# GRU input sums of 24 steps kept in memory and put back into PSUM, and the last 24 steps done in whole gates

### What is the reference?

```python
def lstm(x, h, c, Wx, Wh, b):            # per step
    i, f, o, g = split(x @ Wx + b + h @ Wh)
    c = sigmoid(f) * c + sigmoid(i) * tanh(g)
    h = sigmoid(o) * tanh(c)

def gru(x, h, ...):                      # per step t
    z = sigmoid([x, h] @ Wz + bz)
    r = sigmoid([x, h] @ Wr + br)
    cand = tanh([x, r * h] @ Wh + bh)
    h_new = (1 - z) * h + z * cand       # the output of the step
    h = tanh(h_new @ Wp + bp) if (t + 1) % 4 == 0 and t < T - 1 else h_new

x = x + lstm(x); out = x + gru(x)
```

### Which lines change?

- For steps 0 to 23 the input products of R, Z and C are closed as sums of their own (`last` true). VectorE adds their two slots and the bias slot into `kept`, a ring of 4 in SBUF; ScalarE copies each into a fourth slot of the bank, and the state products then overwrite slots 1 and 2. A gate is now the sum of slots 1 to 3.
- Each kept block (128 x 384 fp32) is also stored in device memory, and for steps 64 to 87 brought back by DMA instead of being computed: the tail has no input products and no split of inputs on GpSimd.
- `HALVED = GRU_STEPS`: no step is done in halves any more. The tail runs whole gates of 128 columns.
- The slots of a bank are laid out slot by slot instead of tile by tile.
- `GRU_ROUGH` is 12 instead of 8, and input products are never rough.
- The multiplication of the state by 0.5 (`h_half`) is gone; the scale of the piece for C's state product takes it over.

```diff
-GRU_ROUGH = 8
+GRU_ROUGH = 12
+KEPT = 3 * COLS
+KEPT_RING = 4
...
+        def slots(b):
+            return ps[:, b, :].rearrange("p (k m s) -> p k m s", k=4, m=N)
+        def fast_slots(k, g, tiles, halved):
+            return slots(fast_bank(g, tiles.start, halved))[:, k:k + 3, tiles, :]
+        def fast_slot(k, g, tiles, halved):
+            return slots(fast_bank(g, tiles.start, halved))[:, k, tiles, :]
+        def kept_input(q):
+            return q < GRU_WARM or q >= L
+        def kept_index(q):
+            return q if q < L else GRU_WARM + q - L
...
-        HALVED = L
+        HALVED = GRU_STEPS
...
+            for q in range(GRU_WARM):
+                sp.wait_ge(kept_made, 3 * (q + 1))
+                if q:
+                    sp.wait_ge(kept_stored, 16 * q)
+                sp.dma_start(kept_store[:, q * KEPT:(q + 1) * KEPT],
+                             kept[:, q % KEPT_RING].rearrange("p g n s -> p (g n s)")).then_inc(kept_stored, 16)
+            sp.wait_ge(kept_stored, 16 * GRU_WARM)
+
+            def bring_back(n):
+                sp.wait_ge(c_kept, 2 * (GRU_WARM + n - KEPT_RING + 1))
+                sp.dma_start(kept[:, n % KEPT_RING].rearrange("p g n s -> p (g n s)"),
+                             kept_store[:, n * KEPT:(n + 1) * KEPT]).then_inc(kept_back[n % KEPT_RING], 16)
...
             def gru_product(g, q, piece, state, first, last, ready=None, made=None):
                 halved = q >= HALVED
-                return product(lambda m: bank(fast_bank(g, m, halved))[:, m], TWO_BANKS if halved and g != Z_ else ONE_BANK,
-                               piece, state, first, last, q < GRU_ROUGH, ready, made)
+                return product(lambda m: slots(fast_bank(g, m, halved))[:, 1:3, m, :], TWO_BANKS if halved and g != Z_ else ONE_BANK,
+                               piece, state, first, last, q < GRU_ROUGH and not first, ready, made)
...
-                ins = gru_product(g, q, gru_x(g), x1_parts[:, q % 2], True, False)
-                if g == C_:
-                    ins.then_inc(x1_used, 1)
+                ins = gru_product(g, q, gru_x(g), x1_parts[:, q % 2], True, kept_input(q))
+                ins.then_inc(x1_mm, 1)
+
+            def gru_input(g, q):
+                if kept_input(q):
+                    back_in, of_each = {R_: (r_kept, 2), Z_: (z_kept, 1), C_: (c_kept, 2)}[g]
+                    pe.wait_ge(back_in, of_each * (kept_index(q) + 1))
...
-                gru_product(R_, q, gru_h(R_), state, False, True, ready, r_mm)
-                gru_product(Z_, q, gru_h(Z_), state, False, True).then_inc(z_mm, 1)
+                gru_input(R_, q)
+                gru_product(R_, q, gru_h(R_), state, kept_input(q), True, ready, r_mm)
+                gru_input(Z_, q)
+                gru_product(Z_, q, gru_h(Z_), state, kept_input(q), True).then_inc(z_mm, 1)
...
             for q in range(L - 1, GRU_STEPS):
                 gru_rz(q)
-                if q >= HALVED:
-                    gru_x_products(C_, q)
                 gru_c(q)
-                more = q + 1 < GRU_STEPS
-                if more:
-                    gru_x_products(R_, q + 1)
                 if gru_prop(q):
                     gru_p(q)
-                if more:
-                    gru_x_products(Z_, q + 1)
...
+            def put_back(g, q):
+                n = kept_index(q)
+                if q < L:
+                    act.wait_ge(kept_made, 3 * q + 1 + g)
+                else:
+                    act.wait_ge(kept_back[(q - L) % KEPT_RING], 16 * ((q - L) // KEPT_RING + 1))
+                taken, of_each, done = {R_: (r_sum, 2, r_kept), Z_: (z_sum, 1, z_kept), C_: (c_sum, 2, c_kept)}[g]
+                if q:
+                    act.wait_ge(taken, of_each * q)
+                halved = q >= HALVED
+                for tiles in pieces_of(g, halved):
+                    nc.scalar.copy(fast_slot(3, g, tiles, halved),
+                                   kept[:, n % KEPT_RING, g, tiles]).then_inc(done, of_each // len(pieces_of(g, halved)))
...
+                if kept_input(j):
+                    for g in (R_, Z_, C_):
+                        put_back(g, j)
             for q in range(L - 1, GRU_STEPS):
+                more = L <= q + 1 < GRU_STEPS
                 gru_gate(R_, q, back_half[:, 1:2])
+                if more:
+                    put_back(R_, q + 1)
                 gru_z(q)
                 gru_gate(C_, q, back[:, 1:2])
+                if more:
+                    put_back(Z_, q + 1)
+                    put_back(C_, q + 1)
...
-            split_x1(L)
             for q in range(L - 1, GRU_STEPS):
                 make_keep(q)
-                if q >= L and q + 1 < GRU_STEPS:
-                    split_x1(q + 1)
                 make_out(q)
...
+            def fast_total(dst, three, done, by=1):
+                v.tensor_reduce(out=dst, in_=three.rearrange("p k m s -> p m s k"), axis=AX.X, op=ALU.add).then_inc(done, by)
...
-            def gru_half(q):
-                if q % CHUNK:
-                    dve.wait_ge(g_ready, 2 * q)
-                else:
-                    dve.wait_ge(prop_made, q // CHUNK + 1)
-                v.tensor_scalar(h_half[:], gru_before(q), 0.5, None, ALU.mult).then_inc(g_half, 1)
...
+            def keep_inputs(q):
+                if q >= KEPT_RING:
+                    dve.wait_ge(kept_stored, 16 * (q - KEPT_RING + 1))
+                if q >= KEPT_RING:
+                    dve.wait_ge(c_kept, 2 * (q - KEPT_RING + 1))
+                for g in (R_, Z_, C_):
+                    dve.wait_ge(x1_mm, 3 * q + 1 + g)
+                    fast_total(kept[:, q % KEPT_RING, g], fast_slots(0, g, WHOLE[0], False), kept_made)
...
+                if kept_input(j):
+                    keep_inputs(j)
```

More of the change, by code:

```diff
@@ L52, with segments_kernel @@
 TOLERANCE = 2.0 ** -20
-def segments_kernel(nc, x, h0, weights, biases, x1_store, out):
+def segments_kernel(nc, x, h0, weights, biases, x1_store, kept_store, out):
     T = x.shape[1] // N
@@ L97, in segments_kernel @@
         h_end = sb("h_end", [P, N, SEGS])
-        h_half = sb("h_half", [P, N, SEGS])
+        kept = sb("kept", [P, KEPT_RING, 3, N, SEGS])
         rh = sb("rh", [P, N, SEGS])
@@ L130, in segments_kernel @@
         state_back = sb("state_back", [P, 1])
-        weight_scale = sb("weight_scale", [P, 2])
+        weight_scale = sb("weight_scale", [P, 3])
         weight_back = sb("weight_back", [P, 2])
@@ L149, in segments_kernel @@
             sem(f"l_{n}") for n in ("gate_mm", "gate_sum", "gate_tanh", "uv_made", "c_made", "c_tanh", "o_made", "x1_made"))
-        x1_split, x1_ready, x1_used, g_high, g_ready, g_half = (
-            sem(f"g_{n}") for n in ("x1_split", "x1_ready", "x1_used", "high", "ready", "half"))
+        x1_split, x1_ready, x1_used, g_high, g_ready = (
+            sem(f"g_{n}") for n in ("x1_split", "x1_ready", "x1_used", "high", "ready"))
         r_mm, z_mm, c_mm, p_mm, r_sum, z_sum, c_sum, p_sum, r_tanh, z_tanh, cand_tanh, p_tanh = (
@@ L158, in segments_kernel @@
         halves_ready, g_summed, out_made, out_stored = (sem(f"g_{n}") for n in ("halves_ready", "summed", "out_made", "out_stored"))
+        x1_mm, kept_made, kept_stored, r_kept, z_kept, c_kept = (
+            sem(f"g_{n}") for n in ("x1_mm", "kept_made", "kept_stored", "r_kept", "z_kept", "c_kept"))
+        kept_back = [sem(f"g_kept_back{n}") for n in range(KEPT_RING)]
         near_made, near_mm, verdict = (sem(n) for n in ("all_near_made", "all_near_mm", "verdict"))
@@ L217, in groups, with scale_of @@
             return L // CHUNK if main else 0
+        def scale_of(i):
+            n = 2 if i == gru_h(C_) else int(i >= LSTM_PIECES)
+            return weight_scale[:, n:n + 1]
         def judged(eng):
@@ L257, in _ @@
                 sp.dma_start(arena[:, i + SHIFT, :], weights[:, i * PIECE:(i + 1) * PIECE]).then_inc(loaded[i], 16)
+            for q in range(GRU_WARM):
[9 more added lines that the diff above has]
+                             kept_store[:, n * KEPT:(n + 1) * KEPT]).then_inc(kept_back[n % KEPT_RING], 16)
+            for n in range(KEPT_RING):
+                bring_back(n)
             for k in range(L // CHUNK):
                 q = GRU_WARM + k * CHUNK
+                for n in range(q - L + KEPT_RING + 1, q - L + KEPT_RING + 1 + CHUNK):
+                    if KEPT_RING <= n < GRU_WARM:
+                        bring_back(n)
                 sp.wait_ge(out_made, (k + 1) * CHUNK)
@@ L315, in product @@
                             for w in range(parts):
-                                ins = mm(out_tile(m)[:, 0:2, :].rearrange("p k s -> p (k s)"),
-                                         part(piece, w)[:, n * D + m * P:n * D + (m + 1) * P],
-                                         state[:, n, :, :].rearrange("p k s -> p (k s)"),
+                                ins = mm(out_tile(m), part(piece, w)[:, n * D + m * P:n * D + (m + 1) * P], state[:, n, :, :],
```

(69 more changed lines are left out.)

9 lines of the change are left out of this document (3 added, 6 removed).

### What did one profiled run look like?

How to read it: one execution, slowest core, us unless ns; L and a number is a source line. 1 busy time by engine, 2 the same in 40 slices (tenths; PEclk the granted TensorE clock), 3 DMA queues, 4 the chain that set the end, 5 groups by cost and what they waited for, 6 DMA issues and landing times.

```text
span 1371.2 us, 87518 instructions; the slowest of 8 cores (1364.7 to 1371.2 us)
## 1 busy us (share of the span) xinstructions
PE 1217.6 (89%) x40868; PEld 1206.1 (88%) x40868; DVE 913.8 (67%) x2627; ACT 379.0 (28%) x964; POOL 294.0 (21%) x671
## 2 busy tenths in 40 slices
PE   0167799999999999999999999999999999787785
PEld 0157799999999999999999999999999999677775
DVE  4977778875876665656566565656565666566665
ACT  0333322442332222322222232322222222222222
POOL 0011100311222212111222222222222222222222
PEclk9999999999999999999999999999999999999998
DMA  9800000000000000000000000000000000000000
GB/s 280 302 2 4 3 5 4 5 5 5 5 5 4 5 5 5 5 5 5 5 12 12 4 13 12 4 12 5 12 12 5 12 12 4 11 11 11 18 12 13
DMA packets 5268, 29.82 MB, mean 22 GB/s; under 512 B 800, under 2 KB 800, under 8 KB 2848
## 3 DMA queue, kind: packets, MB, share of 16 engines
q1 hardware_dynamic: 4896, 24.14, 5.4%
HBM read 19.94 MB, written 4.19 MB: 18 GB/s over the span
## 4 chain that ended last, share of the span: by engine, by line
PE 77%; DVE 14%; ACT 4%; POOL 2%; issue 2%; DMA 1%; DVEq 0%; POOLq 0%; SPq 0%; ACTq 0%
PE ps L316 77%; DVE pre L842 3%; DVE g_pre L842 2%; ACT g_gates L510 2%; DVE arena L819 1%; DVE piece_max L775 1%; DMA xs<-in_x 1%; ACT gates L510 1%; POOL keep L654 1%; POOL x_parts L627 1%; DVE rh L924 1%; DVE rh_parts L929 1%; DVE largest L796 1%; ACT za L540 1%; DVE h_parts L895 1%
## 5 line engine op out<-in xcount | busy, mean ns | idle before, releaser
L316 PE MATMUL ps<-x_parts,arena 128*128 128x64 f16 x20096 | 625.1, 194 | 49.0 <-POOL x_parts L627 38.3
L316 PEld LDWEIGHTS ps<-x_parts,arena 128*128 128x128 f16 x20096 | 604.6, 98 | 55.4 <-POOL x_parts L627 41.1
L316 PE MATMUL ps<-h_parts,arena 128*128 128x64 f16 x12032 | 370.3, 193 | 31.4 <-DVE h_parts L895 22.3
L316 PEld LDWEIGHTS ps<-h_parts,arena 128*128 128x128 f16 x12032 | 359.4, 98 | 34.2 <-DVE h_parts L895 24.6
L842 DVE TENSOR_REDUCE g_pre<-ps 128x128 f32<-128x384 f32 (+1 forms) x340 | 161.8, 491 | 269.2 <-PE ps L316 269.2
L842 DVE TENSOR_REDUCE pre<-ps 128x128 f32<-128x384 f32 x416 | 225.4, 553 | 61.7 <-PE ps L316 60.5
L510 ACT ACTIVATE g_gates<-g_pre,back_half 128x128 f32<-128x128 f32 (+1 forms) x200 | 75.8, 389 | 520.9 <-DVE g_pre L842 520.9
L510 ACT ACTIVATE gates<-pre,back_half 128x128 f32<-128x128 f32 x312 | 125.3, 402 | 261.1 <-DVE pre L842 258.4
L316 PE MATMUL ps<-g_parts,arena 128*128 128x64 f16 x4704 | 152.7, 193 | 5.0 <-DVE g_parts L964 4.5
L316 PEld LDWEIGHTS ps<-g_parts,arena 128*128 128x128 f16 x4704 | 144.2, 98 | 5.7 <-issue 5.3
L625 POOL CAST x_parts<-xs 128x128 f16<-128x128 f32 (+1 forms) x192 | 57.9, 302 | 282.4 <-PE ps L316 245.0
(11 more groups left out here) (86 smaller groups left out, 787.9 us busy)
## 6 DMA issues: line engine op xcount, KB each, us to landing
arena<-in_weights SPq DMA_DIRECT2D x15, 1024.0 KB, 34.2
xs<-in_x SPq DMA_DIRECT2D x1, 4096.0 KB, 17.4
out<-y SPq DMA_DIRECT2D x16, 256.0 KB, 2.5
h_raw<-in_h SPq DMA_DIRECT2D x1, 2.0 KB, 1.7
bias_raw<-in_biases SPq DMA_DIRECT2D x1, 16.0 KB, 3.2
```

The source lines that it names most:

```text
L316: ins = mm(out_tile(m)[:, 0:2, :].rearrange("p k s -> p (k s)"), part(piece, w)[:, n * D + m * P:n * D + (m + 1) * P], state[:, n, :, :].r ...
```

### How long did it take before?

| | before |
|---|---|
| time, median of 3 | 1371.39 us (1371.35 to 1371.8) |
| the profiled execution | 1372.89 us, span 1371.2 us on its slowest core |
| spans of the 8 cores | 1364.7 to 1371.2 us, mean granted clock 0.993 to 0.997 |
| PE busy | 1217.6 us (89%), 40868 matmuls, mean 193 or 194 ns of one |
| DVE busy | 913.8 us (67%) |
| ACT busy | 379.0 us (28%) |
| POOL busy | 294.0 us (21%) |
| chain that ended last | PE 77%, DVE 14%, ACT 4%, POOL 2% |

### Did it help?

Slower: a run takes 4.6% more time than it did.

The kernel with the change takes 1434.69 us (median of 4 runs, 1434.29 to 1436.82) against 1371.6 us before: 63 us more, ratio 1.0459 with a 95% interval of 1.0441 to 1.0477. The forecast was 1415 us with a range up to 1428 us: right in direction, 20 us short in size, and the time lies outside the range.

What follows compares the result with a forecast made beforehand. The prediction took the main loop as bound by matmuls and the last 24 steps by a dependent chain. 1371.4 + 38 (last 24 steps) + 5 (matmuls) + 1 (kept sums) = 1415 us, 8 in 10 between 1388 and 1428 us.

Steps and rivals of the forecast that it cites:

- The stage is a chain, not a matmul stream: Last 24 GRU steps: each step is a chain of dependent work, not bound by matmuls; 184 us before the change.
- the input products fit into it almost free: Last 24 steps, kernel before: input products add almost nothing to the chain of dependent work; no separate size given.
- Whole gates cost more than the fewer matmuls give: Last 24 steps at full clock: whole gates without input products take 191 us, 7 us more than before.
- The clock falls: Last 24 steps: pauses put TensorE at 1.2 GHz for most of the stage, which gets about 38 us longer.
- The matmuls of the main loop: Main loop: input products become full (+384 matmuls), four more steps have rough state products (-208); 5 us more.
- The kept sums in the main loop: Main loop: the kept sums and their copies run beside matmuls and add 1 us.
- The way to a time that is not slower: Last 24 steps: clock holds, whole steps fall to 6.6 us, kernel takes 1370 us; chance of faster 0.05.

### Why the change made the kernel 63 us slower, and what was right and wrong in the forecast

The kernel with the change took 1434.7 us, the one before 1371.6 us. The lengths of the last 24 steps, in us, each from the trace of one execution, with the granted clock between 1210 and 1360 us:

| input sums in the last 24 steps | in halves | in whole gates |
|---|---|---|
| computed there, between the state products | 185.8, clock 1.00 (kernel before) | 213.7, clock 0.93 |
| kept, and as many matmuls whose results nobody uses put in the pauses | 160.8, clock 1.00 | 195.7, clock 1.00 |
| kept, nothing in their place | 183.3, clock 0.73 | 221.4, clock 0.67 (kernel with the change) |

**The main cause is the last 24 steps done in whole gates, 38 us (183.3 to 221.4); next to it stand 800 added matmuls in the main loop, 22 us, and a low TensorE clock, 22 us.** Keeping the input sums in place of computing them is worth 25 us by itself (185.8 to 160.8), but the matmuls that it removes had held TensorE's clock (with as many put into the pauses it is 1.00 again), and the low clock takes 22 us of it back (160.8 to 183.3). So the last 24 steps got 36 us longer. The main loop got 26 us longer, 22 of them because 800 matmuls were added to it.

**The stage is a chain, not a matmul stream: right. That the input products fit into it almost free: wrong.** The forecast said that the last 24 steps are bound by a chain of sums, tanh and state updates into which the input products fit almost free. At full clock, with 96 matmuls a step whose results nobody uses, a plain step in halves took 5.93 us against 7.30 us with the input products: as many matmuls, but no wait for the split of the inputs on GpSimd, which had kept TensorE waiting for 28.9 us in 150 us, and no state product that stands behind 64 input products. Over the 24 steps that is the 25 us. In the forecast's sum this did no harm, as it took the stage before and the whole step from rows of their own.

**Whole gates cost more than the fewer matmuls give: right.** The forecast gave 191 us at full clock, from one whole step of the kernel before; with the clock held at 1.00 that stage took 195.7 us. It did not say how large the halves' worth is by itself: 35 us at full clock (160.8 to 195.7), 38 us at the low one. It compared whole gates without input products to halves with them, 191 to 184 us, and so saw the two as nearly a draw. The worth of one depends on the other: with the input products still computed, whole gates alone cost 28 us, of which some 9 us are the clock's by the rows of that kernel. By that estimate the kept sums are worth 25 us in halves and only some 9 us in whole gates.

**The clock falls: right; that the size fits so well is in part luck.** The forecast expected TensorE, busy for 3 us of 7.2, at 1.2 GHz for most of the stage, and the stage 38 us longer. The granted clock was 0.67 between 1210 and 1360 us, so at the low level for two thirds of the time, and the stage was 36 us longer; filling the pauses with matmuls brought the clock to 1.00 and took 26 us off. Two errors cancel in the forecast's figure: it had the stage at full clock 5 us too short (191 for 195.7 us) and the cost of the clock 5 us too high (31 for 26 us), as it expected the low level for four fifths of the time. In one step the clock was back for C's products, at the end of a run of R's and Z's of 3.5 us, and fell in the pause of 2.75 us behind them; in the next it came back only at the end of C's products, when nothing was left to run. The Trainium skill, in "TensorE: Matmul & The Clock Gate", section "HAM oscillation — how this bites in real kernels", describes a kernel whose short bursts of matmuls, parted by waits, fall to the low clock in each round of the loop. The trace agrees: between 1298 and 1328 us R's and Z's products began at 0.50 in each step, with 1.00 in between.

**The matmuls of the main loop: wrong, and this is the step that failed.** The forecast put 5 us on this term. It said that four more steps get rough state products, so that the main loop gains 384 - 208 = 176 matmuls and 5 us. In the changed kernel a product is rough (16 matmuls for 32) only if it is `not first`, that is, if it doesn't open an accumulation. With the input sum closed and put back through another slot, the state product of steps 0 to 23 now does open one, and the propagation always did. So no product of the GRU is rough any more, in any step, and the 12 in `GRU_ROUGH` has no effect: the term should have been 800 matmuls, and it measured 20 to 22 us. Against the kernel before that is 384 input, 384 state and 32 propagation matmuls, 800 in all. The counts show it: 40868 - 2304 + 800 = 39364, as the page has it. The group of C's state products shows it alone; the first line is from the page of the kernel before, the second from that of the one after (count, then busy us and mean ns, then idle us before):

```profile
L316 PE MATMUL ps<-rh_parts,arena 128*128 128x64 f16 x2688 | 93.0, 193 | 1.4 <-DVE rh_parts L929 1.3
```

```profile
L358 PE MATMUL ps<-rh_parts,arena 128*128 128x64 f16 x2816 | 103.1, 197 | 17.8 <-DVE rh_parts L995 17.2
```

It has 8 steps x 16 = 128 matmuls more, where four more rough steps would have taken 64 away. The kernel before with nothing changed but all its GRU products in full took 1394.2 us against 1374.0 us, with exactly 800 matmuls more. The changed kernel with rough state products given back in steps 0 to 7 (416 matmuls fewer) took 1424.8 us against 1434.7 us, and the main loop ended 10 us earlier. With 22 us in place of 5 us, the forecast's sum would have been 1432 us.

**The kept sums in the main loop: 4 us instead of 1 us.** Its end is 26 us later, and 22 us later with the 800 matmuls alone. Between 300 and 1150 us TensorE waited for 4.2 us in the changed kernel (1.3 us for ScalarE's copies of the kept sums, 2.9 us for nothing that the profile names) and for 0.5 us in the kernel before with all products in full, which is of the size of the rest. No run took the sums, the copies and the stores apart.

**The way to a time that is not slower: did not occur.** It wanted whole steps of 6.6 us at a clock that holds. With the clock held by added matmuls a whole step still took 7.24 us, near the 7.16 us that the forecast had added up from the kernel before; no split of inputs ran then, and the step did not get shorter by it.

Even with halves and a held clock the kernel took 1376.5 us, a ratio of 1.0017 to the one before: what the shorter last 24 steps give (25 us), the longer main loop takes.

### What carries over to other kernels?

When a change takes work out of an engine's pauses, price the pauses too: here 96 matmuls a step that nobody needed were worth 26 us in whole gates and 22 us in halves, because they held the clock. Where a change splits an accumulation, follow every condition that hangs on `first` or `last`, and work the instruction count out of the diff for each kind of product; a wrong count here was 17 of the 20 us that were missed. And try each part of a change alone and with the others: two parts that looked like a draw together were 25 us of gain and, on top of it, 35 us of loss, where the whole gates without the kept sums lost 28 us.

### What did the runs show of the hardware?

The granted clock fell in a kernel with as many matmuls as the one before. With whole gates and the input products in place, TensorE was busy for 113.7 of 150 us and the granted clock was 0.93, while the kernel before, busy for 118.0 of 150 us, had 1.00, and so had the changed kernel with unused matmuls in its pauses, busy for 116.0 of 150 us. After a pause of 1.48 us, from 1223.20 to 1224.68 us, the clock went to 0.50 at about 1225 us, while 64 input products had begun to run; these took 3.21 us in place of 2.04 us, and the step 9.32 us in place of 7.77 us. Such steps made the whole gates alone about 9 us dearer than their chain.

And in the changed kernel the clock came back again and again and was mostly spent in a pause: between 1301.5 and 1304.5 us it was 1.00, and hardly more than C's 32 matmuls ran in that time.
